# Second mixture of experts: ten batches by sorted slots and six densely, in place of twelve and four

## The chip, the cores and the metric

The kernel runs on one core of one Trainium2 chip. The metric is the device time of one execution in microseconds; the kernel before takes 2913.23 us, the median of three runs (2907.68 to 2916.18). A core has five engines with instruction streams of their own: TensorE (PE, matmuls), VectorE (DVE), ScalarE (ACT), GpSimd (POOL) and SyncE (SP). They wait for each other by semaphores. Data moves by DMA, which an engine issues on its queue; SP issues most here, and GpSimd issues the indirect ones (gathers and scatters by a list of rows).

## The reference, cut to what matters

A batch of 16 sequences of 256 tokens with 128 channels runs through six layers: a routed feed-forward, a retention, the same feed-forward again, a relative attention with a mixture of 32 experts, a plain attention, and the relative attention with the mixture a second time. The change concerns the last one. Its mixture is:

```python
x2 = _layernorm(src, ln2_g, ln2_b)
sel = jax.nn.sigmoid(x2 @ sel_w)                       # 32 experts
scores, idx = jax.lax.top_k(sel, K)                    # K = 4
gate = (jax.nn.one_hot(idx, E, dtype=sel.dtype) * scores[..., None]).sum(-2)
h = jax.nn.relu(jnp.einsum('bsd,edh->bseh', x2, keys)) # every expert
moe_out = jnp.einsum('bseh,ehd,bse->bsd', h, values, gate)
return src + moe_out
```

Each token so needs 4 of the 32 experts. Each expert is a pair of 128x128 matrices, `keys` and `values`, with a ReLU between. All is fp32.

## The kernel before, in words

The last relative attention goes batch by batch. Beside it, the class `Opening` selects the experts of each finished batch. For the first 12 batches (`SENT`) it makes a place for each of a token's four choices, in a region of `slots` in device memory sorted by expert, and GpSimd scatters the token's row there, eight indirect DMAs a batch (`send`, L2536). For the last 4 batches it only keeps the gates, a 256x32 array per batch that is zero but for the four chosen (`gate_left`, `gate_kept`), and the tokens themselves (`x2d`).

`last_mixture` (L3371) then has two halves.

In the rounds (`ROUNDS`, 32) the sorted slots go through the experts: SP loads four tiles of 128 slots (`load`, L3431), TensorE transposes them (`turn_x`, L3493), multiplies with the keys of each tile's expert (`hidden`, L3501), turns back (`turn_h`, L3510) and multiplies with the values (`output`, L3518); VectorE takes the results (`take_y`, L3628), and SP and ScalarE store them into the same slots (L3436). SP's queue is the order of the program: at step r it loads round r and stores part of round r-8. Gate arrays of a dense group are transposed in a round named in `TURNS` and stored to memory by SP (L3440). Two gate loads (L3448), 1 MB each, are put on the queue after the store of round 20, which is ahead of the loads of rounds 29 to 31. The rest of the gate loads come after all y stores have landed.

In the dense half, groups of 512 tokens (two batches) go through all 32 experts, one expert a step: TensorE multiplies 512 tokens with the keys (`keep`, L3540), VectorE clips at zero and weighs by the gate in one instruction (`weigh`, L3662), TensorE adds the product with the values into one PSUM bank (`add`, L3546). Four steps share a gate load; there are two gate buffers. `keep` runs two steps ahead of `add`. After 32 steps, ScalarE copies the sums, TensorE turns them (`turn_sums`, L3554), and VectorE adds them to x (`residual`, L3668).

Beside the dense steps the results of the sorted batches come home: GpSimd gathers, for each tile of 128 tokens, the four rows of its choices (`fetch`, L3696, an indirect DMA each), into a ring of 8 tiles; VectorE mixes them into x, eight instructions a batch (`mix`, L3644). Which step a mix follows stands in `MIXED`. A gather into a ring place that was used waits for the mix that frees it. SP stores finished groups of tokens to the output (L3451).

Of the kernel before, what the change touches and what calls it, by code (L numbers as in the profile page):

```python
# [30 lines left out]
TT = T // P  # L31
# [4 lines left out]
E1, TOPK = 32, 4  # L36
# [3 lines left out]
QUARTET = 4  # L40
REGION = E1 * SHARE + E1 * P
BEFORE = B // SORTS
SENT = 12
WIDE = SENT * T
EPS = 1e-5
SLOTS = 6
# [939 lines left out]
def retention(nc, tag, x_sb, k, io):  # L986
# [4 lines left out]
    with ExitStack() as ctx:  # L991
# [355 lines left out]
        def _(pool):  # L1347
# [15 lines left out]
            def small(s, n):  # L1363
# [22 lines left out]
                if i is not None:  # L1386
                    normal(i)
# [69 lines left out]
def relative_ffn(nc, tag, x_sb, k, w, io, ahead=None, then=None, out=None):  # L1457

    with ExitStack() as ctx:
        opening = Opening(nc, Pool_(nc, ctx, f"{tag}o"), k, w, io) if out is None else \  # L1460
            Opening(nc, Pool_(nc, ctx, f"{tag}o"), k, w, io, 1, SENT)
        with ExitStack() as pair:
# [878 lines left out]
class Opening:  # L2341
# [6 lines left out]
    def __init__(self, nc, a, k, w, io, sorts=SORTS, number=B):  # L2348
        self.nc, self.k, self.w, self.io, self.a = nc, k, w, io, a
        self.batches, self.before = number, number // sorts  # L2350
        self.share, self.offset = (SHARE, k.offset) if number == B else (WIDE, k.wide)
        if number < B:
            kept = B - number
            self.x2d = w.room[:, 8:8 + kept * TT, :].rearrange("p n c -> p (n c)")
            self.gates = w.room[:, 16, :].rearrange("p (n e) -> p n e", e=E1), w.room[:, 17, :].rearrange("p (n e) -> p n e", e=E1)
            self.left = w.room[:, 18, 0:TT * E1].rearrange("p (t e) -> p t e", e=E1)
        self.kv = a.sb("kv", [P, 2, E1, P])
        self.x2, self.x2s = a.sb("x2", [P, self.X2B, TT, C]), a.sb("x2s", [P, T])
        self.s1, self.nb = a.sb("s1", [P, TT, C]), a.sb("nb", [P, TT])
        self.stats, self.mv = a.sb("stats", [P, TT, 6]), a.sb("mv", [P, TT, 2])  # L2360
        self.veps, self.rstd = a.sb("veps", [P, TT]), a.sb("rstd", [P, TT])
        self.sel, self.best = a.sb("sel", [P, TT, E1]), a.sb("best", [P, TT, 8])
        self.half, self.row = w.half, w.row
        self.index, self.number = a.sb("index", [P, TT, 8], U32), a.sb("number", [P, TT, TOPK])
        self.one = a.sb("one", [P, TT, TOPK, E1])
        self.mask, self.sums = a.sb("mask", [P, TT, E1], BF16), a.sb("sums", [P, SORTS, E1], BF16)
        self.place, self.at = a.sb("place", [P, TT, E1]), a.sb("at", [P, TT, TOPK])
        self.over, self.count = a.sb("over", [E1, self.share // P]), a.sb("count", [E1, 1])
        self.spread, self.ends = a.sb("spread", [E1, P], BF16), a.sb("ends", [E1, 2 * E1], BF16)
        self.passed, self.width = a.sb("passed", [P, E1]), a.sb("width", [P, E1])  # L2370
        self.pair, self.table = a.sb("pair", [P, 2]), a.sb("table", [1, SORTS, 2 * P], I32)
        self.spare = a.sb("spare", [P, 2])
        (self.s1_stats, self.s1_aggr, self.s1_veps, self.s1_rstd, self.s1_minus, self.s1_shift, self.x2_ready, self.gate_step,
         self.mask_ready, self.counted, self.sums_ready, self.place_step, self.row_ready, self.table_step, self.table_turn,
         self.table_ready, self.fetched, self.gates_ready) = [a.sem(n) for n in (
             "s1_stats s1_aggr s1_veps s1_rstd s1_minus s1_shift x2_ready gate_step mask_ready counted sums_ready place_step row_ready "
             "table_step table_turn table_ready fetched gates_ready").split()]

        self.sent = [a.sem(f"sent{n}") for n in range(self.X2B)]
# [18 lines left out]
    def normal(self, act, i):  # L2398
        act.wait_ge(self.s1_shift, i + 1)
        if i >= self.X2B:  # L2400
            act.wait_ge(self.sent[i % self.X2B], i // self.X2B * self.DISPATCHED)
        for t in range(TT):
            self.nc.scalar.activation(self.x2[:, i % self.X2B, t, :], self.s1[:, t, :], ACT.Identity, scale=self.rstd[:, t:t + 1],
                                      bias=self.nb[:, t:t + 1]).then_inc(self.x2_ready, 1)
# [966 lines left out]
def last_mixture(nc, tag, x_sb, k, w, opening, out):  # L3371

    AHEAD, GB = 8, 8
    ROUNDS = (SENT * T * TOPK // P + E1) // QUARTET
    XB, YB, W = 8, 6, QUARTET * P
    LATE, SPLIT, LAG = B - 1, 3, 4
    NT = SENT * TT
    GROUP = W // P
    GROUPS = (B * TT - NT) // GROUP
    N = GROUPS * E1  # L3380
    LOADED, LB, HB, OUT_LAG = 4, 2, 3, 2
    with ExitStack() as ctx:
# [6 lines left out]
        kept, yt = a.sb("kept", [P, HB, W]), a.sb("yt", [P, W])  # L3389
        scratch = nc.dram_tensor(f"{tag}_gates", (GROUPS, E1, W), F32, kind="Internal").ap()  # L3390
        x_ps, h_ps, t_ps, y_ps = [a.ps(n, [P, 512]) for n in ("x_ps", "h_ps", "t_ps", "y_ps")]
        side, first = a.ps("side", [P, 512]), a.ps("first", [P, 512])
        spare = a.ps("spare", [P, 2, 512])
        kept_ps, sum_ps = [spare[:, 0, :], spare[:, 1, :], x_ps[:, :]], [first[:, :], y_ps[:, :]]
        (x_turned, xt_ready, h_made, h_ready, h_turned, ht_ready, y_made, y_ready, side_filled, side_taken, mixed,
         gt_stored, kept_made, kept_ready, kept_used, sum_ready, sum_turned, finished, stored) = [a.sem(n) for n in (
            "x_turned xt_ready h_made h_ready h_turned ht_ready y_made y_ready side_filled side_taken "
# [4 lines left out]
        fetched = [a.sem(f"fetched{n}") for n in range(GB)]  # L3402
        block = ctx.enter_context(nc.Block())
        TURN, SELECT, GATES = 1, 2, 3
        TURNS = {7: 0, 12: 1}
        MIXED = [6 * i + 10 for i in range(SENT)]
        x_t = x_sb[:, :, :]

        def all_sent(eng, batches):
# [10 lines left out]
        def _(sp):  # L3420
# [29 lines left out]
            def store_tokens(first):  # L3450
                sp.dma_start(out.rearrange("b (t p) c -> p (b t) c", p=P)[:, first:first + GROUP, :], x_t[:, first:first + GROUP, :])\  # L3451
                    .then_inc(stored, 16)

            def store_mixed(g):
                sp.wait_ge(mixed, (g + 1) * GROUP * TOPK)
                store_tokens(g * GROUP)

            for r in range(ROUNDS + AHEAD):
                if r < ROUNDS:
                    load(r)  # L3460
                if r >= AHEAD:
                    store(r - AHEAD)
                if r - AHEAD in TURNS:
                    store_gates(TURNS[r - AHEAD])
                if r - AHEAD == 20:
                    for q in range(LB):
                        load_gates(q)
            for n in range(YB):
                sp.wait_ge(y_out[n], 16 * QUARTET * len(range(n, ROUNDS, YB)))
            for q in range(LB, N // LOADED):  # L3470
                load_gates(q)
                if q >= 6 and q % 3 == 0:
                    store_mixed(q // 3 - 2)
            sp.wait_ge(finished, 1)
            store_tokens(NT)
            for g in range(4, NT // GROUP):
                store_mixed(g)
            sp.wait_ge(finished, 2)
            store_tokens(NT + GROUP)
            for n in range(LB):  # L3480
                sp.wait_ge(gate_in[n], 16 * (N // LOADED // LB))
            sp.wait_ge(stored, 16 * (B * TT // GROUP))
# [2 lines left out]
        def _(pe):  # L3485
# [57 lines left out]
            def add(n):  # L3543
                g, e = divmod(n, E1)
                pe.wait_ge(kept_ready, n + 1)
                nc.tensor.matmul(sum_ps[g], values[:, e * P:(e + 1) * P], kept[:, n % HB, :], start=(e == 0), stop=(e == E1 - 1))\  # L3546
                    .then_inc(kept_used, 1)

# [373 lines left out]
```

## Time and profile before

| what | value |
| --- | --- |
| median of three runs | 2913.23 us (2907.68 to 2916.18) |
| profiled execution | 2902.36 us |
| its span | 2900.6 us |
| mean granted TensorE clock | 0.933 of full speed |
| busy over the span: PE, DVE, ACT, POOL | 86%, 69%, 54%, 57% |

The last mixture stands at the end of the span, from about 2620 us on; the first dense matmul begins at 2735.20 us. A share of busy time is a mean over stages with different limits, so the stage is read by itself, in stretches and by the timeline of the engines. In a timeline a row may gather several instructions (x2), and square brackets give the idle time of the engine just before the row and what ended it. Some releasers carry names that can't be meant, as a DMA of a layer that had long ended; then the profile had no record of the event waited for.

### The profile page before, as it was taken

How to read it: one execution, taken by the hardware profiler on the slowest of the kernel's cores; microseconds unless marked ns; L12 is line 12 of the kernel's file. 1: busy time of each engine (PE TensorE's matmuls, PEld its weight loads, DVE VectorE, ACT ScalarE, POOL GpSimd, SP SyncE). 2: the span in 40 equal slices, each digit the busy share in tenths (PEclk: the TensorE clock that was granted, in tenths of full speed). 3: DMA queues.
4: the chain of work that ended last, by engine and by line, in shares of the span. 5: the costliest groups of instructions: out<-in, count | busy, mean ns of one | idle time of the engine just before them, and what ended most of it. 6: DMA issues, size and time to landing. Idle time of an engine off the chain costs nothing. (4 is left out here: it accounts for less than half of the span.)

```text
span 2900.6 us, 61594 instructions
## 1 busy us (share of the span) xinstructions
PE 2480.2 (86%) x20066; PEld 1961.8 (68%) x20066; DVE 2006.6 (69%) x4822; ACT 1564.2 (54%) x4621; POOL 1667.0 (57%) x2278
## 2 busy tenths in 40 slices
PE   7999798799979999999585658787999999997867
PEld 5888576588858777777474635454787777777623
DVE  5554587455468999999463466674889999985525
ACT  2333344233369888888421135566898888882100
POOL 4333564432256888888514356753668888870164
PEclk9999899899979999999786868999999999999979
DMA  3840565650022222223154465543222222224534
GB/s 114 337 163 1 114 138 115 275 218 1 1 65 48 59 56 58 60 55 110 47 161 119 113 134 99 114 100 62 45 47 59 60 59 60 60 95 130 175 121 158
DMA packets 260059, 290.44 MB, mean 100 GB/s; under 512 B 31474, under 2 KB 224242, under 8 KB 250514
## 3 DMA queue, kind: packets, MB, share of 16 engines
q1 hardware_dynamic: 210850, 241.37, 30.6%
q0 software_dynamic: 14336, 29.39, 3.8%
q10 hardware_dynamic: 34560, 15.74, 1.9%
q8 instruction: 167, 2.74, 0.4%
q14 instruction: 146, 1.20, 0.2%
HBM read 122.35 MB, written 159.71 MB: 97 GB/s over the span
## 5 line engine op out<-in xcount | busy, mean ns | idle before, releaser
L2844 ACT ACTIVATE f4a_pr<-f4a_sr,f4a_nm 128x256 f32<-128x256 f32 x512 | 239.1, 479 | 55.5 <-DVE f4a_nm L2910 54.4
L2844 ACT ACTIVATE f6a_pr<-f6a_sr,f6a_nm 128x256 f32<-128x256 f32 x512 | 238.9, 479 | 50.4 <-DVE f6a_nm L2910 50.2
L3046 POOL TENSOR_TENSOR f4a_rr<-a5b_room 128x256 f32<-128x256 f32 x256 | 198.4, 775 | 82.4 <-DVE a5b_room L2918 75.4
L3046 POOL TENSOR_TENSOR f6a_rr<-a5b_room 128x256 f32<-128x256 f32 x256 | 195.2, 763 | 78.3 <-DVE a5b_room L2918 71.2
L2027 DVE TENSOR_REDUCE a_nm<-a_sr 128x2 f32<-128x512 f32 x256 | 167.2, 684 | 90.3 <-PE a_sr L1747 79.5
L2918 DVE TENSOR_TENSOR a5b_room<-f6a_ur,f6l_turn 128x512 f32<-128x512 f32 x256 | 174.4, 682 | 32.0 <-PE f6a_ur L2701 30.3
L2918 DVE TENSOR_TENSOR a5b_room<-f4a_ur,f4a_turn 128x512 f32<-128x512 f32 x256 | 174.3, 681 | 31.2 <-PE f4a_ur L2701 29.6
L3696 POOL DMA_INDIRECT f6m_back<-slots,a5b_row x96 | 90.9, 947 | 170.3 <-DMA slots<-f6m_y 117.8
L2716 PE MATMUL f4a_sr<-f4a_pe_hi,f4a_rr_hi 128*128 128x256 f32 x512 | 188.0, 367 | 0.0
L2716 PE MATMUL f6a_sr<-f6l_pe_hi,f6a_rr_hi 128*128 128x256 f32 x512 | 187.7, 367 | 0.0
L2910 DVE TENSOR_REDUCE f4a_nm<-f4a_sr 128x2 f32<-128x512 f32 x256 | 174.8, 683 | 18.3 <-PE f4a_sr L2718 14.3
L2910 DVE TENSOR_REDUCE f6a_nm<-f6a_sr 128x2 f32<-128x512 f32 x256 | 175.0, 684 | 17.7 <-PE f6a_sr L2718 17.3
L2536 POOL DMA_INDIRECT slots<-f4o_x,a5b_row x128 | 128.1, 1001 | 59.8 <-DVE a5b_row L2528 35.9
L2713 PE MATMUL f4a_sr<-all_ks,all_qs 96*128 96x256 bf16 x512 | 143.4, 280 | 16.5 <-ACT f4a_pr L2844 14.3
L2713 PE MATMUL f6a_sr<-all_ks,all_qs 96*128 96x256 bf16 x512 | 143.3, 280 | 16.2 <-ACT f6a_pr L2844 14.1
L2728 PE MATMUL f4a_tr<-all_table,f4a_pr 128*128 128x128 f32 x1024 | 153.4, 272 | 2.8 <-ACT f4a_pr L2844 2.8
L2728 PE MATMUL f6a_tr<-all_table,f6a_pr 128*128 128x128 f32 x1024 | 153.6, 273 | 0.1
L3052 POOL TENSOR_TENSOR f6a_rr_lo<-f6a_rr,f6a_rr_hi 128x256 fp32r<-128x256 f32 x192 | 147.1, 766 | 0.9 <-ACT f6a_rr_hi L2883 0.9
L3052 POOL TENSOR_TENSOR f4a_rr_lo<-f4a_rr,f4a_rr_hi 128x256 fp32r<-128x256 f32 x192 | 146.3, 762 | 0.0
L2718 PE MATMUL f4a_sr<-f4a_pe_hi,f4a_rr_lo 128*128 128x256 f32 x512 | 145.1, 283 | 0.0
L2717 PE MATMUL f4a_sr<-f4a_pe_lo,f4a_rr_hi 128*128 128x256 f32 x512 | 144.7, 283 | 0.0
L2717 PE MATMUL f6a_sr<-f6l_pe_lo,f6a_rr_hi 128*128 128x256 f32 x512 | 144.7, 283 | 0.0
(607 smaller groups left out, 8306.3 us busy)
## 6 DMA issues: line engine op xcount, KB each, us to landing
slots<-f_zero SPq DMA_DIRECT2D x136, 512.0 KB
f6m_gate<-f6m_gates SPq DMA_DIRECT2D x16, 1024.0 KB
f4m_xr<-slots SPq DMA_DIRECT2D x192, 64.0 KB
slots<-f4m_y ACTq DMA_DIRECT2D x144, 64.0 KB
f6m_xr<-slots SPq DMA_DIRECT2D x128, 64.0 KB
r_scratch<-r_parts SPq DMA_DIRECT2D x32, 192.0 KB, 2.4
all_qs<-r_scratch SPq DMA_DIRECT2D x16, 384.0 KB, 4.9
all_ks<-r_scratch SPq DMA_DIRECT2D x16, 384.0 KB, 6.9
```

Source lines behind the costliest of these rows:

```text
L2027: nc.vector.tensor_reduce(nm[:, r // 2, t, at_:at_ + 2], sr[:, g % SB, :].rearrange("p (x s) -> p x s", x=2), AX.X, ALU.max, negate=True). ...
L2536: self.nc.gpsimd.indirect_dma_start(self.w.slots, bass.IndirectOffsetOnAxis(ap=self.row[:, i * TT + t, c:c + 1], axis=0), self.x2[:, i % s ...
L2713: nc.tensor.matmul(out, qs[0:ROWS, lead.buffer(b[0]), h, t * P:(t + 1) * P], ks[0:ROWS, lead.buffer(b[0]), h, :], start=True, stop=False)
L2716: nc.tensor.matmul(out, rr_hi[at], pe_hi[:, :], start=False, stop=False)
L2717: nc.tensor.matmul(out, rr_hi[at], pe_lo[:, :], start=False, stop=False)
L2718: mm = nc.tensor.matmul(out, rr_lo[at], pe_hi[:, :], start=False, stop=True)
L2728: mm = nc.tensor.transpose(ring.bank(b, n // 2)[:, o:o + P], pr[:, n % 4, x, st * P:(st + 1) * P], k.ident)
L2844: last = nc.scalar.activation(pr[:, n % 4, x, :], sr.bank(b, n)[:, x * T:(x + 1) * T], ACT.Exp, bias=nm[:, n % SB, x:x + 1], accum_out=zs[ ...
L2910: nc.vector.tensor_reduce(nm[:, n % SB, :], sr.bank(b, n).rearrange("p (x s) -> p x s", x=2), AX.X, ALU.max, negate=True).then_inc(nm_read ...
L2918: nc.vector.tensor_tensor(tmp[:, hs % 2, :, :], ur.bank(b, hs).rearrange("p (u t) -> p u t", u=2), turn[:, :, :], ALU.mult).then_inc(ur.em ...
L3046: nc.gpsimd.tensor_tensor(rr[:, hs % RAW, :], tmp[:, hs % 2, 0, :], tmp[:, hs % 2, 1, :], ALU.add)\
L3052: nc.gpsimd.tensor_tensor(rr_lo[:, hs % RRS, :], rr[:, hs % RAW, :], rr_hi[:, hs % RRS, :], ALU.subtract)\
```

## The change

`SENT` is 10 in place of 12, so 28 rounds in place of 32, 80 gathers in place of 96, ten mixes, three dense groups in place of two, 96 dense steps in place of 64, 24 gate loads in place of 16, and three gate arrays to turn and store. The mixes follow every eighth step from step 12 on, in place of every sixth from step 10. The first two gate loads are put on SP's queue at step `ROUNDS + 1`, behind the last row load. The third group's sums use the bank of the first. The stores to the output are put at other places between the gate loads. In `Opening` the token and gate arrays of six batches get more room, and the wait in `normal` counts only batches that were sent.

```diff
--- before.py
+++ after.py
@@ -40,7 +40,7 @@
 QUARTET = 4
 REGION = E1 * SHARE + E1 * P
 BEFORE = B // SORTS
-SENT = 12
+SENT = 10
 WIDE = SENT * T
 EPS = 1e-5
 SLOTS = 6
@@ -2352,8 +2352,8 @@
         if number < B:
             kept = B - number
             self.x2d = w.room[:, 8:8 + kept * TT, :].rearrange("p n c -> p (n c)")
-            self.gates = w.room[:, 16, :].rearrange("p (n e) -> p n e", e=E1), w.room[:, 17, :].rearrange("p (n e) -> p n e", e=E1)
-            self.left = w.room[:, 18, 0:TT * E1].rearrange("p (t e) -> p t e", e=E1)
+            self.gates = [w.room[:, 20 + n, :].rearrange("p (n e) -> p n e", e=E1) for n in range(kept // TT)]
+            self.left = w.room[:, 23, 0:TT * E1].rearrange("p (t e) -> p t e", e=E1)
         self.kv = a.sb("kv", [P, 2, E1, P])
         self.x2, self.x2s = a.sb("x2", [P, self.X2B, TT, C]), a.sb("x2s", [P, T])
         self.s1, self.nb = a.sb("s1", [P, TT, C]), a.sb("nb", [P, TT])
@@ -2398,7 +2398,7 @@
     def normal(self, act, i):
         act.wait_ge(self.s1_shift, i + 1)
         if i >= self.X2B:
-            act.wait_ge(self.sent[i % self.X2B], i // self.X2B * self.DISPATCHED)
+            act.wait_ge(self.sent[i % self.X2B], len(range(i % self.X2B, min(i, self.batches), self.X2B)) * self.DISPATCHED)
         for t in range(TT):
             self.nc.scalar.activation(self.x2[:, i % self.X2B, t, :], self.s1[:, t, :], ACT.Identity, scale=self.rstd[:, t:t + 1],
                                       bias=self.nb[:, t:t + 1]).then_inc(self.x2_ready, 1)
@@ -3391,7 +3391,7 @@
         x_ps, h_ps, t_ps, y_ps = [a.ps(n, [P, 512]) for n in ("x_ps", "h_ps", "t_ps", "y_ps")]
         side, first = a.ps("side", [P, 512]), a.ps("first", [P, 512])
         spare = a.ps("spare", [P, 2, 512])
-        kept_ps, sum_ps = [spare[:, 0, :], spare[:, 1, :], x_ps[:, :]], [first[:, :], y_ps[:, :]]
+        kept_ps, sum_ps = [spare[:, 0, :], spare[:, 1, :], x_ps[:, :]], [first[:, :], y_ps[:, :], first[:, :]]
         (x_turned, xt_ready, h_made, h_ready, h_turned, ht_ready, y_made, y_ready, side_filled, side_taken, mixed,
          gt_stored, kept_made, kept_ready, kept_used, sum_ready, sum_turned, finished, stored) = [a.sem(n) for n in (
             "x_turned xt_ready h_made h_ready h_turned ht_ready y_made y_ready side_filled side_taken "
@@ -3402,8 +3402,8 @@
         fetched = [a.sem(f"fetched{n}") for n in range(GB)]
         block = ctx.enter_context(nc.Block())
         TURN, SELECT, GATES = 1, 2, 3
-        TURNS = {7: 0, 12: 1}
-        MIXED = [6 * i + 10 for i in range(SENT)]
+        TURNS = {7: 0, 10: 1, 13: 2}
+        MIXED = [8 * i + 12 for i in range(SENT)]
         x_t = x_sb[:, :, :]
 
         def all_sent(eng, batches):
@@ -3462,21 +3462,22 @@
                     store(r - AHEAD)
                 if r - AHEAD in TURNS:
                     store_gates(TURNS[r - AHEAD])
-                if r - AHEAD == 20:
+                if r == ROUNDS + 1:
                     for q in range(LB):
                         load_gates(q)
             for n in range(YB):
                 sp.wait_ge(y_out[n], 16 * QUARTET * len(range(n, ROUNDS, YB)))
             for q in range(LB, N // LOADED):
                 load_gates(q)
-                if q >= 6 and q % 3 == 0:
-                    store_mixed(q // 3 - 2)
-            sp.wait_ge(finished, 1)
-            store_tokens(NT)
+                if q >= 10 and q % 4 == 2:
+                    store_mixed((q - 10) // 4)
+                if q == 14 or q == 22:
+                    sp.wait_ge(finished, q // 8)
+                    store_tokens(NT + (q // 8 - 1) * GROUP)
             for g in range(4, NT // GROUP):
                 store_mixed(g)
-            sp.wait_ge(finished, 2)
-            store_tokens(NT + GROUP)
+            sp.wait_ge(finished, GROUPS)
+            store_tokens(NT + (GROUPS - 1) * GROUP)
             for n in range(LB):
                 sp.wait_ge(gate_in[n], 16 * (N // LOADED // LB))
             sp.wait_ge(stored, 16 * (B * TT // GROUP))
@@ -3543,6 +3544,8 @@
             def add(n):
                 g, e = divmod(n, E1)
                 pe.wait_ge(kept_ready, n + 1)
+                if e == 0 and g >= 2:
+                    pe.wait_ge(sum_ready, g - 1)
                 nc.tensor.matmul(sum_ps[g], values[:, e * P:(e + 1) * P], kept[:, n % HB, :], start=(e == 0), stop=(e == E1 - 1))\
                     .then_inc(kept_used, 1)
 
```


Of SP, the end of the rounds. Before, the last store ahead of the gate loads and what follows (`f6m_xr` are a round's rows, `f6m_gate` the gate rows, `f6m_y` the results that are stored):

```order
1358 L3431 ISA
1359 L3431 DMA f6m_xr<-slots 128x128
1360 L3436 DMA slots<-f6m_y 128x128
1361 L3448 DMA f6m_gate<-f6m_gates 128x2048 x2
1362 L3415 TENSOR_LOAD f6o_table
1363 L3431 ISA
1364 L3431 DMA f6m_xr<-slots 128x128
```


and now:

```order
1347 L3431 ISA
1348 L3431 DMA f6m_xr<-slots 128x128
1349 L3431 ISA
1350 L3431 DMA f6m_xr<-slots 128x128
1351 L3436 DMA slots<-f6m_y 128x128 x3
1352 L3448 DMA f6m_gate<-f6m_gates 128x2048 x2
1353 L3436 DMA slots<-f6m_y 128x128 x6
```


The pair of gate loads stood ahead of three rounds' row loads and now stands behind the last of them, with three stores in between.

Of VectorE, the end of the program. Before (`f6m_kept` is a weighed product, `f6m_back` gathered rows, `f6m_t_ps` the turned sums):

```order
3559 L3644 SCALAR_TENSOR_TENSOR all_x<-f6m_back,a5b_half,all_x 128x128 x8
3560 L3662 SCALAR_TENSOR_TENSOR f6m_kept<-f6m_x_ps,f6m_gate 128x512
3561 L3662 SCALAR_TENSOR_TENSOR f6m_kept<-f6m_spare,f6m_gate 128x512 x2
3562 L3662 SCALAR_TENSOR_TENSOR f6m_kept<-f6m_x_ps,f6m_gate 128x512
3563 L3662 SCALAR_TENSOR_TENSOR f6m_kept<-f6m_spare,f6m_gate 128x512
3564 L3644 SCALAR_TENSOR_TENSOR all_x<-f6m_back,a5b_half,all_x 128x128 x24
3565 L3668 SCALAR_TENSOR_TENSOR all_x<-f6m_t_ps,all_x 128x512
```


and now:

```order
3551 L3665 SCALAR_TENSOR_TENSOR f6m_kept<-f6m_spare,f6m_gate 128x512
3552 L3647 SCALAR_TENSOR_TENSOR all_x<-f6m_back,a5b_half,all_x 128x128 x8
3553 L3665 SCALAR_TENSOR_TENSOR f6m_kept<-f6m_spare,f6m_gate 128x512
3554 L3665 SCALAR_TENSOR_TENSOR f6m_kept<-f6m_x_ps,f6m_gate 128x512
3555 L3665 SCALAR_TENSOR_TENSOR f6m_kept<-f6m_spare,f6m_gate 128x512 x2
3556 L3665 SCALAR_TENSOR_TENSOR f6m_kept<-f6m_x_ps,f6m_gate 128x512
3557 L3665 SCALAR_TENSOR_TENSOR f6m_kept<-f6m_spare,f6m_gate 128x512 x2
3558 L3665 SCALAR_TENSOR_TENSOR f6m_kept<-f6m_x_ps,f6m_gate 128x512
3559 L3665 SCALAR_TENSOR_TENSOR f6m_kept<-f6m_spare,f6m_gate 128x512 x2
3560 L3665 SCALAR_TENSOR_TENSOR f6m_kept<-f6m_x_ps,f6m_gate 128x512
3561 L3671 SCALAR_TENSOR_TENSOR all_x<-f6m_t_ps,all_x 128x512
```


Three mixes, 24 instructions, stood between the last weighing and the last residual; now the last mix stands eleven weighings before the end.

Of GpSimd, the end of the program, before against now:

```order
 L2390 TENSOR_TENSOR f6o_veps<-f6o_mv,all_half 128x2
 L2392 TENSOR_TENSOR f6o_rstd<-f6o_veps,all_half 128x2
 L2394 TENSOR_TENSOR f6o_veps<-f6o_mv,f6o_rstd 128x2
 L2396 TENSOR_TENSOR f6o_nb<-f6o_veps,all_half 128x2
-L3696 DMA f6m_back<-slots,a5b_row 128x128 x96
+L3699 DMA f6m_back<-slots,a5b_row 128x128 x80
```


The run of gathers keeps its place and is 16 shorter.

## Rows read from the trace of the kernel before

**Rows 1.** Timeline of TensorE, dense steps: start, us, engine, line, operation [idle before]

```profile
2739.57 1.02 PE L3546 MATMUL f6m_first<-f6m_kept,f6o_kv 128*128 128x512 f32 x2
...
2758.46 1.02 PE L3546 MATMUL f6m_first<-f6m_kept,f6o_kv 128*128 128x512 f32 x2
...
2796.19 1.44 PE L3546 MATMUL f6m_first<-f6m_kept,f6o_kv 128*128 128x512 f32 x2
...
2887.90 2.74 PE L3546 MATMUL f6m_y_ps<-f6m_kept,f6o_kv 128*128 128x512 f32 x6
...
2891.32 0.66 PE L3554 MATMUL f6m_t_ps<-all_table,f6m_yt 128*128 128x128 f32 x4 [0.69 <-ACT f6m_yt L3614]
```

**Rows 2.** Windows: stretch, length, busy us (count) of PE, PEld, DVE, ACT, POOL; clock, DMA, GB/s

```profile
2735.00:2758.00 23.00, 22.80 (x49) 10.01 (x50) 10.44 (x21) 0.00 (x0) 14.78 (x16) 0.93 0.44 149
2758.00:2797.00 39.00, 18.07 (x23) 6.09 (x22) 5.01 (x12) 0.00 (x0) 23.18 (x25) 0.56 0.30 96
2797.00:2817.00 20.00, 20.00 (x48) 8.86 (x47) 10.85 (x25) 0.00 (x0) 14.61 (x16) 1.00 0.64 216
2832.00:2863.00 31.00, 31.00 (x76) 13.69 (x74) 17.76 (x42) 0.27 (x1) 20.30 (x22) 1.00 0.60 202
```

**Rows 3.** Timeline of GpSimd: first, fortieth and forty-first gather of the last mixture

```profile
2738.65 1.04 POOL L3696 DMA_INDIRECT f6m_back<-slots,a5b_row  x1 [117.78 <-DMA slots<-f6m_y]
...
2787.55 0.94 POOL L3696 DMA_INDIRECT f6m_back<-slots,a5b_row  x1 [0.30 <-issue]
...
2797.82 0.94 POOL L3696 DMA_INDIRECT f6m_back<-slots,a5b_row  x1 [9.33 <-DVE all_x L3644]
```

**Rows 4.** Timeline of GpSimd and TensorE in the first mixture

```profile
1540.77 0.98 POOL L3354 DMA_INDIRECT f4m_back<-slots,a5b_row  x1 [55.95 <-DMA slots<-f4m_y]
...
1575.54 2.07 PE L3173 MATMUL f4m_h_ps<-f4o_kv,f4m_xt 128*128 x8 [19.24 <-DVE f4m_h L3262]
```

**Rows 5.** Timeline of VectorE in the second relative attention, the same step of four batches

```profile
2108.70 0.34 DVE L2973 RECIPROCAL f6a_rz<-f6a_zs 128x32 f32<-128x32 f32 x1
...
2143.59 0.34 DVE L2973 RECIPROCAL f6a_rz<-f6a_zs 128x32 f32<-128x32 f32 x1
...
2508.77 0.34 DVE L2973 RECIPROCAL f6a_rz<-f6a_zs 128x32 f32<-128x32 f32 x1
...
2545.32 0.34 DVE L2973 RECIPROCAL f6a_rz<-f6a_zs 128x32 f32<-128x32 f32 x1
```

**Rows 6.** Timeline of TensorE, the last rounds and the first dense matmul

```profile
2706.57 0.66 PE L3493 MATMUL f6m_x_ps<-all_table,f6m_xr 128*128 128x128 f32 x4 [1.19 <-DMA f6m_xr<-slots]
...
2717.74 1.11 PE L3493 MATMUL f6m_x_ps<-all_table,f6m_xr 128*128 128x128 f32 x4 [5.63 <-DMA f6m_xr<-slots]
...
2725.11 0.60 PE L3493 MATMUL f6m_x_ps<-all_table,f6m_xr 128*128 128x128 f32 x4
...
2735.20 3.44 PE L3540 MATMUL f6m_spare<-a5b_room,f6o_kv 128*128 128x512 f32 x4 [0.78 <-DVE f6m_y L3628]
```

**Rows 7.** Timeline of SyncE in the rounds

```profile
2679.98 1.88 SPq L3431 DMA_DIRECT2D f6m_xr<-slots  x4
...
2682.39 0.42 SPq L3440 DMA_DIRECT2D f6m_gates<-f6m_gt  x1
...
2683.49 1.91 SPq L3431 DMA_DIRECT2D f6m_xr<-slots  x4
...
2686.39 1.88 SPq L3431 DMA_DIRECT2D f6m_xr<-slots  x4
...
2707.95 0.92 SPq L3448 DMA_DIRECT2D f6m_gate<-f6m_gates  x2
```

**Rows 8.** Timeline of VectorE: the first mix, the last mixes, the last residual

```profile
2754.12 2.18 DVE L3644 SCALAR_TENSOR_TENSOR all_x<-f6m_back,a5b_half,all_x 128x128 f32<-128x128 f32 x8
...
2888.70 6.38 DVE L3644 SCALAR_TENSOR_TENSOR all_x<-f6m_back,a5b_half,all_x 128x128 f32<-128x128 f32 x24
...
2895.00 0.69 DVE L3668 SCALAR_TENSOR_TENSOR all_x<-f6m_t_ps,all_x 128x512 f32<-128x512 f32 x1
```


## The prediction

> **What bounds the kernel now.** I read first which engine is busy in each stretch of the last mixture (the only stage that the diff reshapes), then the rows of the engine that waits there, and last the engine whose work coincides with the waits.
>
> The stage has two halves. In the rounds, the sorted batches go through TensorE four tiles of 128 slots at a time. In the dense steps, TensorE does two 512-column matmuls a step, `keep` and `add`. From add(0) to add(11) eleven steps take 2758.46 - 2739.57 = 18.89 us, 1.717 us a step [rows 1], and TensorE is busy in 22.80 of 23 us at a granted clock of 0.93 [rows 2]: there the step's length is TensorE's own work. The next stretch is different: 39 us with 18.07 us of TensorE work and 5.01 us of VectorE work, clock 0.56, and GpSimd at 23.18 us, all of it gathers [rows 2]. add(16) begins at 2796.19 where five steps after 2758.46 would be 2767.05, so this stall costs 29.1 us [rows 1]. GpSimd's rows say what runs at that time: gathers every 1.25 us without a pause from 2738.65 to 2787.55, forty of them, then a pause of 9.33 us for a mix [rows 3]. Eight microseconds into that pause TensorE is back at its pace, and 20.00 of 20 us busy afterwards [rows 2]. DMA is not the scarce thing in the stall: its share is 0.30 there and 0.64 in the undisturbed stretch that follows [rows 2].
>
> The first mixture shows the same. Its gathers begin at 1540.77, and a `hidden` matmul at 1575.54 follows 19.24 us of idle TensorE [rows 4]. So I read it as: while GpSimd issues indirect DMAs back to back for more than some 20 us, a finished matmul is announced late, and VectorE, which needs the announcement, starts late. Gathers in bursts with pauses do nothing: from 2832 to 2863 TensorE is busy 31.00 of 31 us with 22 gathers beside it [rows 2].
>
> Over the whole dense half, 61 steps from add(0) at 1.717 us, with 0.4 us for one turning of sums, would reach add(61) at 2739.57 + 104.7 + 0.4 = 2844.7; it comes at 2887.90 [rows 1] (x2 in a row is one `add`, x6 the last three). The stalls cost 43.2 us in all, 29.1 in the first run of gathers and 14.1 in later ones.
>
> **The change part by part,** against the profiled execution's own 2902.36 us, which is 10.87 us under the median of 2913.23.
>
> Attention before the mixture. Two more batches take the dense selection and skip indices, places and eight scattered sends each (1 us of GpSimd a send). A batch without a dispatch beside it takes 2143.59 - 2108.70 = 34.89 us, one with it 2545.32 - 2508.77 = 36.55 [rows 5]. Twice the difference: -3.3 us. The bounds are zero, if the other engines fill the place, and twice as much, -6.6.
>
> Rounds. Four fall away (32 to 28). The fifth from the end begins at 2706.57, the last at 2725.11: -18.5 us [rows 6]. This stretch contains the row load that came late by 5.63 us [rows 6], right behind the two gate loads of 1 MB issued at 2707.95 [rows 7]. In the changed order these loads stand behind the last row load, so the remaining rounds keep their normal pace, and the wait goes with the four rounds. Is a new wait late next? The gate rows must be there for the first weighing, 2735.20 - 2725.11 = 10.1 us after the last round's start, plus the first `keep`. Two loads took at most 2717.74 - 2707.95 = 9.8 us from issue to the release of the row loads behind them, and are issued before the last round starts. They are hidden by some 2 us; were they late, the price is those few us. The third store of gates on SP costs a little: between loads of rows 2683.49 - 2679.98 = 3.51 us with a gate store, 2686.39 - 2683.49 = 2.90 without [rows 7], so +0.6 us, in the rounds that SP's issue paces. Sum -17.9; bounds -11 (four plain rounds at 2.90 with the wait still paid elsewhere) and -20.
>
> Dense steps. 96 in place of 64: 32 x 1.717 = +55.0 us, and one more turning of sums, +0.4. No bound below this in the trace: TensorE is full in the undisturbed stretches [rows 2]. The wait of the third group's first `add` for the copied first sums is free, since that copy is thirty steps old by then. Eight more gate loads lie under the steps as the first sixteen do: four steps are 6.9 us for 1 MB that a pair took under 9.8 us to bring.
>
> Tail. Before, 24 mix operations of three batches stand between the last weighing and the last residual, 2888.70 to 2895.00, while the transposes had been there since 2891.32 + 0.66 [rows 1, 8]. Now all ten mixes lie inside the steps and the residual follows the transposes: about 2892.05, -2.95 us.
>
> Without the stalls the sum is -3.3 - 17.9 + 55.4 - 2.95 = +31.3 us.
>
> Stalls. The mixes come every eight steps (13.7 us) instead of six (10.3 us), and there are 80 gathers for 96. A mix frees room for eight gathers, 10 us of GpSimd, so after the first run every burst of 8 ends before the next mix and pauses follow it: the second and third stall, 14.1 us, should go. The first run stays: the ring holds eight tiles, 32 gathers or 40 us, and the first mix, after step 12 instead of 10, still falls inside these 40 us (the first mix was at 2754.12 [rows 8], two steps on are 2757.6, 19 us after the first gather), so the run is 40 gathers again. Cost 29.1, bounds 20 (were the run 32 gathers only: ten us shorter) and nothing on one side, 43 to 56 (the stalls stay, or grow with the half again as many steps) on the other. Taken: 29.1, the row itself. The stall term is -14.1.
>
> Total +17.2: 2919.6 for a profiled execution, 2930 for the median.
>
> **The rivals.** Bounds for "no change" are 0.3% or 8.7 us, about what runs of this kernel can tell.
>
> *The stall is not paid again.* If the shifted mixes break the first run of gathers, or if its cause was something else in the first twelve steps, the 43.2 us vanish: 2902.4 + 31.3 - 43.2 = 2890.5, median 2901. Faster by 0.4%; it decides as soon as less than 3 us of stall is left, and is "same" up to 20 us. For it: bursts with pauses are harmless [rows 2]. Against: the ring's first 32 gathers depend on no mix.
>
> The Trainium skill ("SBUF — State Buffer", section "Who interferes with whom") says that DMA has ports of its own, and that a VectorE instruction with at most one SBUF input, outside its two-port modes, does not contend with GpSimd. The weighing reads PSUM and one SBUF tile, so by that rule gathers could not hold it, the stall would need another cause, and this rival's 2901 would be as good as mine. The trace here speaks against taking the rule as the whole story: TensorE, VectorE and DMA are all mostly idle while only GpSimd goes on [rows 2, 3], and again in another stage [rows 4].
>
> *The stalls stay or grow.* If 1-us pauses do not suffice, or the gate loads (half as many again) are what delays, 43 to 56 us are paid: 2902.4 + 31.3 + 0 to 13 = 2934 to 2947, median 2945 to 2957.
>
> *The gate move does nothing:* the wait moves to the first weighing, +5 us, 2935.
>
> **How the numbers follow.** My case with the small variant 0.60, no stall 0.15, stalls stay 0.17, something between the first two (20 us of stall or less, median 2913 to 2922) 0.08. Likeliest 2930, its own range 2920 to 2939. The 8-in-10 range runs from 2901 to 2948. Faster 0.15, same 0.15, slower 0.70.
>
> **What would show it.** 28 rounds with no TensorE wait over 2 us on a row load near their end; steps of 1.717 us; forty gathers back to back and beside their second half one stall of 25 to 35 us; bursts of eight, pauses of 3 us and no stall after; the last residual right behind the transposes. Wrong if the stall is missing, or if bursts of eight still hold TensorE.

## The result and the profile after

On one chip, 19 runs each: the kernel before 2907.68 us, the changed one 2923.83 us (medians; 2910.91 to 2929.78). The ratio is 1.0048, 95% interval [1.0036, 1.0060]: slower by 14 us by the ratio (the two medians are 16 us apart). The prediction had 2930 against a shown median of 2913.23, a ratio of 1.0058. The profiled execution has a span of 2918.2 us against 2900.6, 17.6 more.

The timeline of TensorE in the changed kernel (start, us, engine, line, operation, idle before) answers to [rows 1, 6]: the last round, the first `keep`, the first `add`, then a `keep` ahead of the stall, some adds around it and the end.

```profile
2705.24 0.60 PE L3494 MATMUL f6m_x_ps<-all_table,f6m_xr 128*128 128x128 f32 x4
...
2715.33 1.98 PE L3541 MATMUL f6m_spare<-a5b_room,f6o_kv 128*128 128x512 f32 x4 [0.79 <-DVE f6m_y L3631]
...
2718.01 1.02 PE L3549 MATMUL f6m_first<-f6m_kept,f6o_kv 128*128 128x512 f32 x2
...
2737.76 1.02 PE L3541 MATMUL f6m_x_ps<-a5b_room,f6o_kv 128*128 128x512 f32 x2
...
2740.33 1.02 PE L3549 MATMUL f6m_first<-f6m_kept,f6o_kv 128*128 128x512 f32 x2
...
2747.26 2.07 PE L3549 MATMUL f6m_first<-f6m_kept,f6o_kv 128*128 128x512 f32 x2 [5.06 <-DVE f6m_kept L3665]
...
2775.96 2.07 PE L3549 MATMUL f6m_first<-f6m_kept,f6o_kv 128*128 128x512 f32 x2 [3.92 <-DVE f6m_kept L3665]
...
2779.22 1.02 PE L3549 MATMUL f6m_first<-f6m_kept,f6o_kv 128*128 128x512 f32 x2
...
2908.85 2.74 PE L3549 MATMUL f6m_first<-f6m_kept,f6o_kv 128*128 128x512 f32 x6
...
2912.28 0.66 PE L3557 MATMUL f6m_t_ps<-all_table,f6m_yt 128*128 128x128 f32 x4 [0.69 <-ACT f6m_yt L3617]
```

The last round starts at 2705.24, and no wait for rows stands in the three rounds before it; the last, of 1.92 us, is at 2694.55. The first `keep` comes 19.87 us earlier than at 2735.20. The step is 1.717 us again: (2740.33 - 2718.01)/13. From add(13) at 2740.33 to add(18) at 2779.22 it takes 38.89 us where five steps are 8.59: one stall of 30.3 us, and after it none, down to the last adds.

What VectorE did meanwhile, the first mix, the weighings in the stall and the last residual (as [rows 8]):

```profile
2735.99 2.18 DVE L3647 SCALAR_TENSOR_TENSOR all_x<-f6m_back,a5b_half,all_x 128x128 f32<-128x128 f32 x8
...
2746.52 0.69 DVE L3665 SCALAR_TENSOR_TENSOR f6m_kept<-f6m_x_ps,f6m_gate 128x512 f32<-128x512 f32 x1 [7.71 <-DMA f4m_xr<-slots]
...
2756.32 0.69 DVE L3665 SCALAR_TENSOR_TENSOR f6m_kept<-f6m_spare,f6m_gate 128x512 f32<-128x512 f32 x1 [9.11 <-issue]
...
2767.52 0.69 DVE L3665 SCALAR_TENSOR_TENSOR f6m_kept<-f6m_spare,f6m_gate 128x512 f32<-128x512 f32 x1 [10.51 <-issue]
...
2775.22 0.69 DVE L3665 SCALAR_TENSOR_TENSOR f6m_kept<-f6m_x_ps,f6m_gate 128x512 f32<-128x512 f32 x1 [7.01 <-DMA f4m_xr<-slots]
...
2912.97 0.69 DVE L3671 SCALAR_TENSOR_TENSOR all_x<-f6m_t_ps,all_x 128x512 f32<-128x512 f32 x1 [3.23 <-PE f6m_t_ps L3557]
```

A weighing follows the one before by 8 to 11 us, and the `add` that waits for it starts right behind its end (2746.52 + 0.69 and 2747.26): the hand-over from VectorE to TensorE is prompt. The `keep` that the weighing at 2746.52 takes in is the one at 2737.76, over by 2738.8 as the profile has it (ends of matmuls are modelled there): the weighing starts some 8 us later. It is the hand-over from TensorE to VectorE that is late.

GpSimd in the same stretch (as [rows 3]):

```profile
2719.87 1.04 POOL L3699 DMA_INDIRECT f6m_back<-slots,a5b_row  x1 [99.37 <-issue]
...
2768.77 0.95 POOL L3699 DMA_INDIRECT f6m_back<-slots,a5b_row  x1 [0.30 <-issue]
...
2782.48 0.95 POOL L3699 DMA_INDIRECT f6m_back<-slots,a5b_row  x1 [12.76 <-DVE all_x L3647]
```

These are the first gather, the fortieth, and the forty-first after a pause of 12.76 us; the bursts of eight that follow have pauses of some 4 us between them. The mix at 2735.99 came in time to make the first run forty long, as forecast.

In windows (columns as in [rows 2]) the three parts are:

```profile
2715.00:2741.00 26.00, 25.67 (x60) 11.51 (x61) 12.00 (x23) 0.00 (x0) 16.21 (x17) 1.00 0.60 201
2741.00:2779.00 38.00, 15.59 (x19) 5.17 (x18) 4.05 (x6) 0.00 (x0) 21.75 (x23) 0.64 0.26 77
2779.00:2905.00 126.00, 126.00 (x301) 56.08 (x300) 69.77 (x147) 1.20 (x2) 37.83 (x40) 1.00 0.53 183
```

In the stall the granted clock is 0.64; for the 126 us after it TensorE is busy in all of them, with 40 gathers beside it in bursts of eight.

SP at the end of the rounds (as [rows 7]): the last row load and the two gate loads.

```profile
2701.59 1.88 SPq L3431 DMA_DIRECT2D f6m_xr<-slots  x4
...
2704.97 2.49 SPq L3448 DMA_DIRECT2D f6m_gate<-f6m_gates  x2
```

And the second relative attention (as [rows 5]), its second and its last batch, of the changed kernel:

```profile
2111.65 0.34 DVE L2973 RECIPROCAL f6a_rz<-f6a_zs 128x32 f32<-128x32 f32 x1
...
2609.86 0.33 DVE L2973 RECIPROCAL f6a_rz<-f6a_zs 128x32 f32<-128x32 f32 x1
```

and the last batch of the kernel before:

```profile
2610.22 0.33 DVE L2973 RECIPROCAL f6a_rz<-f6a_zs 128x32 f32<-128x32 f32 x1
```

The changed one starts 2.95 us later here (2111.65 against 2108.70), ahead of all that was changed, and ends 0.36 us earlier. So the 17.6 us of the spans are made up of +2.95 that doesn't belong to the change, -3.3 in attention, -19.5 from there to the first `keep`, +40.8 from the first `keep` to the last `add` (193.52 us in place of 152.70) and -3.3 in the tail. Without the first of these it is +14.7, near the 14 us of the ratio.

### The profile page after: what moved, and what is told of

Same layout as the page of the kernel before. It is cut to its first block and busy times, and to the rows that moved or that the text cites. A ratio compares the mean times of both kernels' runs of the same rounds, so it can differ in the third digit from the quotient of the medians.

```text
span 2918.2 us, 61477 instructions
## 1 busy us (share of the span) xinstructions
PE 2516.4 (86%) x20096; PEld 1974.7 (68%) x20096; DVE 2007.4 (69%) x4805; ACT 1566.0 (54%) x4619; POOL 1638.3 (56%) x2246
## 5 line engine op out<-in xcount | busy, mean ns | idle before, releaser
L3699 POOL DMA_INDIRECT f6m_back<-slots,a5b_row x80 | 75.8, 947 | 151.3 <-issue 121.9
```

## The experiments

Each kernel was run beside the kernel before on one chip; ratios are to that one. A useful measure inside a trace is the time from the first `keep` to the start of the last adds: 193.52 us in the changed kernel. With 96 steps and no stall it is 163.2, as two of the kernels below have it; what lies above is stall. For 64 steps the same without 32 steps of 1.717 us and one turning of sums (0.4) is 107.9, an estimate.

**Pauses between the gathers.** The decisive test: does the stall go when only the timing of gathers is changed?

```diff
 def fetch(n):                     # second mixture, GpSimd
     if n >= GB:
         pool.wait_ge(mixed, ...)
+    if n:
+        pool.wait_ge(kept_ready, 4 * n)
```

> The changed kernel, and GpSimd waits before each tile's four gathers until four more dense steps have been weighed, so 5 us of gathers are followed by a pause of about 1.9 us. Theory (gathers issued back to back for over some 20 us hold up the hand-over from TensorE to VectorE): the one stall of 30.3 us goes, 96 steps run at 1.717 us each, the span falls from 2918 to about 2888 us and the ratio to the kernel before from 1.005 to about 0.994. Rival (the stall comes from the gate loads or from the start of the dense half, gathers only happen to run beside it): the stall stays, ratio 1.005. Second rival (1.9 us of pause are too short): the stall is shorter but there, ratio 0.995 to 1.005.

Ratio 0.9956 [0.9939, 0.9972]. The stall is gone. TensorE's first `keep`, its only wait over half a microsecond in the dense steps, and the last adds are

```profile
2721.13 1.98 PE L3541 MATMUL f6m_spare<-a5b_room,f6o_kv 128*128 128x512 f32 x4 [0.79 <-DVE f6m_y L3631]
...
2746.84 1.12 PE L3549 MATMUL f6m_first<-f6m_kept,f6o_kv 128*128 128x512 f32 x2 [0.55 <-DVE f6m_kept L3665]
...
2885.15 2.74 PE L3549 MATMUL f6m_first<-f6m_kept,f6o_kv 128*128 128x512 f32 x6
```

That is 163.2 + 0.8 us, and the windows show TensorE full:

```profile
2745.00:2780.00 35.00, 34.45 (x82) 14.97 (x81) 18.97 (x40) 0.60 (x1) 18.48 (x21) 1.00 0.53 186
2780.00:2887.00 107.00, 107.00 (x257) 47.83 (x256) 57.87 (x120) 0.60 (x1) 43.96 (x45) 1.00 0.57 183
```

So the changed kernel loses 30 us to the timing of the first forty gathers and to nothing else: the same gathers, loads and matmuls are there. The ratio is 0.0016 above the expected 0.994; in this kernel's profile the rounds, which the edit doesn't touch, took 3 us longer, and whether that is the reason isn't shown.

> As the run before it, but GpSimd waits once per two tiles: bursts of eight gathers (10 us) with pauses of about 3.7 us, which is the pattern that later bursts of the changed kernel have. Theory: no stall, ratio about 0.994, the same as with bursts of four. Rival (the first steps of the dense half are sensitive in themselves): a stall of some 30 us stays, ratio 1.005.

The same wait before every second tile only (`n % 2 == 0`). Ratio 0.9966 [0.9950, 0.9983], a little above the expected 0.994; from first `keep` to last adds it takes 165.46 us, 2.3 us of stall. That stall is one wait, and GpSimd's rows say beside what:

```profile
2742.69 1.12 PE L3549 MATMUL f6m_first<-f6m_kept,f6o_kv 128*128 128x512 f32 x2 [1.99 <-DVE f6m_kept L3665]
```

```profile
2719.18 1.04 POOL L3701 DMA_INDIRECT f6m_back<-slots,a5b_row  x1 [102.44 <-issue]
...
2744.10 0.94 POOL L3701 DMA_INDIRECT f6m_back<-slots,a5b_row  x1 [5.12 <-DVE f6m_kept L3665]
```

The first pause comes only at 2739, behind sixteen gathers, since the eight weighings that the second burst waits for were done when the first burst ended. The eight bursts of eight that follow bring no wait. The rival that the first steps are sensitive in themselves falls.

> The changed kernel with a wait per four tiles: bursts of sixteen gathers (20 us), each followed by a pause of about 7.5 us. The stall began some 21 us after the first gather in both kernels. Theory (a run must last over about 20 us before it does harm, and the harm grows with what comes after): little or no stall per burst, at most 3 us each, span 2888 to 2903. Rival (harm grows in proportion to gathers in a burst): about 5 to 10 us for each of five bursts, span over 2910.

The same wait before every fourth tile. TensorE's first `keep` and last adds:

```profile
2721.36 1.98 PE L3541 MATMUL f6m_spare<-a5b_room,f6o_kv 128*128 128x512 f32 x4 [0.78 <-DVE f6m_y L3631]
...
2904.93 2.74 PE L3549 MATMUL f6m_first<-f6m_kept,f6o_kv 128*128 128x512 f32 x6
```

Between them lie 183.57 us: 20.4 us of stall in five bursts of sixteen, 4.1 each on average (2.1 to 6.1 by the starts of the adds). This kernel was run once. My "at most 3 each" was too low, and the span of 2914.3 is on the rival's side of 2910, but the harm does not grow in proportion: a burst of 10 us costs nothing, one of 20 us 4.1, one of 50 us 30.3.

**The mixes' places.** `MIXED` back to `6 * i + 10`.

> The changed kernel with a mix after every sixth dense step from step 10 on, as before, in place of every eighth from step 12: eight gathers (10 us) are allowed every 10.3 us, so nearly no pause follows a burst. Theory: the stalls beside later gathers come back, some 10 to 15 us more in all, ratio 1.008 to 1.010. Rival (the later stalls of the kernel before had another cause, and went because the groups are more): no change, ratio 1.005.

Ratio 1.0097 [1.0065, 1.0128], within the expected size, and at another place than I had said. GpSimd's first gather and the end of its first pause:

```profile
2729.51 1.04 POOL L3699 DMA_INDIRECT f6m_back<-slots,a5b_row  x1 [99.76 <-issue]
...
2803.69 0.94 POOL L3699 DMA_INDIRECT f6m_back<-slots,a5b_row  x1 [14.08 <-DVE all_x L3647]
```

Two mixes now fall into the first run, so it lasts from 2729.51 to 2789.6, 60 us, 48 gathers; 41.9 us of stall in all, of which later gathers have only some 3 us. So a mix every eight steps is worth 11.6 us here mainly by keeping the first run at forty gathers.

The second of these mixes also says something of VectorE:

```profile
2773.29 0.69 DVE L3665 SCALAR_TENSOR_TENSOR f6m_kept<-f6m_spare,f6m_gate 128x512 f32<-128x512 f32 x1 [10.51 <-issue]
2773.90 2.18 DVE L3647 SCALAR_TENSOR_TENSOR all_x<-f6m_back,a5b_half,all_x 128x128 f32<-128x128 f32 x8
```

In the middle of the stall, right behind a weighing that came late, its eight instructions take the usual 2.18 us, though each waits for a gather or for another of VectorE's own. So VectorE isn't slow in the stall; what starts late there are the instructions that wait for TensorE.

**The gate loads.**

```diff
-                if r == ROUNDS + 1:
+                if r - AHEAD == ROUNDS - 12:   # ahead of the last three row loads again
                     for q in range(LB):
                         load_gates(q)
```

> The changed kernel with the first two gate loads put back ahead of the last three row loads. Theory: one of the last rounds waits 5 to 6 us for its rows as in the kernel before, the first dense matmul comes 5 to 6 us later, ratio 1.0065 to 1.007. Rival (the gate move only shifted that wait, 2 MB have to come at some point before the dense half): no change, ratio 1.005.

Ratio 1.0088 [1.0065, 1.0111], more than the expected 1.0065 to 1.007, against 1.0048 [1.0036, 1.0060]: the move is worth 1.5 to 22 us by these intervals. The trace has

```profile
2705.75 1.11 PE L3494 MATMUL f6m_x_ps<-all_table,f6m_xr 128*128 128x128 f32 x4 [5.53 <-DMA f6m_xr<-slots]
...
2722.53 1.98 PE L3541 MATMUL f6m_spare<-a5b_room,f6o_kv 128*128 128x512 f32 x4 [0.78 <-DVE f6m_y L3631]
...
2917.96 2.74 PE L3549 MATMUL f6m_first<-f6m_kept,f6o_kv 128*128 128x512 f32 x6
```

Here the wait of 5.53 us is back, and the stall is 32.2 us. From the last batch of attention to the first `keep` this kernel takes 111.4 us, the eight kernels with the same rounds and the loads behind take 105.5 to 109.4: 2 to 6 us. The rest of the ratio's excess isn't explained. Alone, in the kernel before:

> The kernel before (twelve batches sorted, four dense) with only the gate loads moved behind the last row load. Theory: the wait of 5.6 us of round 29 for its rows goes and nothing takes its place, ratio to the kernel before about 0.998. Rival (the wait moves to the first weighing): no change, ratio 1.000.

Ratio 0.9984 [0.9969, 0.9999], as expected. In its profile the wait is gone and the first `keep` comes at 2729.03, but the dense half is longer, 160.69 us in place of 152.70. GpSimd's first gather and the end of its first pause say why:

```profile
2733.52 1.04 POOL L3696 DMA_INDIRECT f6m_back<-slots,a5b_row  x1 [111.33 <-DMA slots<-f6m_y]
...
2809.20 0.94 POOL L3696 DMA_INDIRECT f6m_back<-slots,a5b_row  x1 [15.63 <-DVE all_x L3644]
```

The first run lasts 60 us, forty-eight gathers, with the mixes after the same steps as in the kernel before. So in this profile something did take the wait's place: the second mix, at 2779.14, fell into the first run.

**What it is about the gathers.** Each gather became a plain copy of 128 consecutive rows on the same GpSimd queue. This kernel and the next were run once each.

> The changed kernel with each gather replaced by a plain copy of 128 consecutive rows of the slots on the same GpSimd queue, so the mixed values are others than the reference's: as many transfers of the same size, without a list of rows. Theory A (what GpSimd does to make up the descriptors of a list holds up the hand-over): copies are cheaper for GpSimd and the stall is gone or far under 30 us, span about 2890. Theory B (any run of transfers issued by GpSimd, or their traffic, does it): a stall of some 30 us stays, span about 2918.

From first `keep` to last adds it takes 163.21 us, so there is no stall; the span is 2898.4. But the first run lasted 17.29 us only, so the copies were cut in two:

> The changed kernel with plain copies in place of the gathers, each copy split into two of 64 rows, so the mixed values are others than the reference's. The first run of plain copies lasted 17.29 us, less than the 21 us after which the stall of gathers began; here it has 64 copies at about 0.54 us, some 35 us. Theory A (the list of rows is what does harm): still no stall, first keep to last add 163 to 165 us. Theory B (any back-to-back issue by GpSimd over 20 us): a stall of 10 us or more, 175 us or more.

It takes 163.21 us again. GpSimd's row and the windows of the same stretch:

```profile
2718.18 57.63 POOL L3701 DMA_DIRECT2D f6m_back<-slots  x112 [100.89 <-DMA slots<-f6m_y]
```

```profile
2718.00:2776.00 58.00, 58.00 (x137) 25.70 (x136) 29.14 (x59) 0.60 (x1) 57.63 (x112) 1.00 0.62 209
```

There are 112 copies back to back for 57.63 us, as much data per pair of copies as a gather has, and TensorE is busy 58.00 of 58.00 us. So neither GpSimd's issuing as such nor the traffic does the harm, but something that comes with a list of rows. What that is, a plain copy can't tell: its rows lie side by side in memory, and GpSimd spends 0.51 us on it where a gather takes 0.95.

**Is ten and six needed for it?** The kernel before, with the gate loads behind, and its gathers begun eight per seven dense steps, mixes after every seventh:

> As the run before it, and the gathers paced: GpSimd begins the next two tiles (eight gathers, 10 us) every seven dense steps (12 us) up to step 63, the rest freely, and a mix follows every seventh step from step 12. Theory: 64 steps without a stall end near 2841 us and then the gathers are the bound: the last 24 run from about 2841 to 2871 us, the mixes and the store end the program at about 2881 us, ratio 0.993, so ten and six would not be needed. Rival (2 us of pause do not suffice): stalls of 10 to 40 us, ratio 0.997 to 1.005.

Ratio 0.9950 [0.9934, 0.9967], between the theory's 0.993 and the rival's 0.997, with some 6 us of stall left. The gathers are the bound then, as expected: the last one starts at 2881.02, 30 us after the last adds. And eight per six steps, mixes as before:

```diff
 def fetch(n):                     # second mixture, kernel before
     if n >= GB:
         pool.wait_ge(mixed, ...)
+    if n and n % 2 == 0 and n < 22:
+        pool.wait_ge(kept_ready, 6 * (n // 2))
```

> The kernel before (twelve and four) with the gate loads behind the last row load, and eight gathers begun every six dense steps (10.3 us) in place of as early as the ring allows; mixes after the same steps as before. There is 0.3 us of pause after 10 us of gathers, unless steps are late, which then lengthens the pause by itself. Theory: the long stall of 29 us can't build up, some stalls as beside the later gathers of the kernel before stay (5 to 7 us per 24 gathers, 15 to 25 us in all), the gathers end about 2860 to 2875 us, ratio 0.987 to 0.993. Rival (0.3 us of pause are as good as none): the same 43 us as before, ratio 0.998.

Ratio 0.9934 [0.9914, 0.9955], at the upper end of what was expected. TensorE's rows:

```profile
2731.19 1.98 PE L3540 MATMUL f6m_spare<-a5b_room,f6o_kv 128*128 128x512 f32 x4 [0.78 <-DVE f6m_y L3628]
...
2764.26 2.07 PE L3546 MATMUL f6m_first<-f6m_kept,f6o_kv 128*128 128x512 f32 x2 [5.71 <-DVE f6m_kept L3662]
...
2840.64 2.07 PE L3546 MATMUL f6m_y_ps<-f6m_kept,f6o_kv 128*128 128x512 f32 x2 [2.52 <-DVE f6m_kept L3662]
...
2857.71 2.74 PE L3546 MATMUL f6m_y_ps<-f6m_kept,f6o_kv 128*128 128x512 f32 x6
```

From first `keep` to last adds this is 2857.71 - 2731.19 = 126.52 us in place of 152.70, 18.6 us of stall. The first run is 24 gathers long here (30 us, a pause of 8.03 us ends it) and costs 9.5 us. A late step holds the next gathers back, so a stall ends itself after 2 to 6 us. With pauses, twelve and four is not behind ten and six: 0.9934 and 0.9956, intervals that overlap.

**The first mixture,** which the changed kernel leaves as it was, by the same means, on top of the first experiment's wait (`y_ready` in place of `kept_ready`, three rounds a tile for tiles 1 to 6; three mixes in the rounds, five behind):

> The changed kernel with a wait before each tile's gathers as in the first run, and the first mixture treated in the same way: there tiles 1 to 6 wait for three more rounds each (8 us for 5 us of gathers), the mixes in the rounds are three in place of four and come every sixth round, five in place of four follow beside the next layer's start. Theory: rounds 33 to 47 of the first mixture no longer wait 10 to 20 us for hand-overs, its gathers end 15 to 26 us earlier, ratio 0.987 to 0.991. Rival (the first mixture is bound by its 64 gathers of 1.25 us whatever their order): no further gain, ratio 0.995.

Ratio 0.9910 [0.9890, 0.9930]. The end of its rounds in this kernel,

```profile
1540.00:1570.00 30.00, 24.86 (x201) 23.79 (x200) 17.00 (x30) 6.48 (x9) 8.60 (x9) 0.94 0.60 166
1570.00:1605.00 35.00, 28.49 (x241) 26.61 (x239) 22.28 (x42) 7.01 (x9) 14.24 (x16) 1.00 0.62 166
```

and in the kernel before:

```profile
1540.00:1570.00 30.00, 8.32 (x59) 7.43 (x57) 3.50 (x6) 1.55 (x2) 22.22 (x24) 0.63 0.42 110
1570.00:1605.00 35.00, 15.95 (x87) 14.79 (x88) 10.95 (x22) 3.11 (x4) 15.56 (x17) 0.60 0.36 96
```

TensorE does in 65 us what took until about 1664 before. But the last gather comes at 1660.64, as in the kernel before (1659.49): forty of the 64 gathers now run behind the rounds, nearly alone, and most of the gain is given back there. The expected earlier end of gathers did not come. A gain did: the last mix ends at 1673.8 us, against 1683.4 in the kernel before. There the rounds held VectorE until 1669.5 and four mixes followed; here the rounds end by 1613 and three mixes are left for after the gathers.

> The kernel before (twelve and four) with the gate loads behind the last row load, the second mixture's gathers begun eight per six steps and the first mixture's paced as in the run before. If both gains add: 0.9934 x (0.991 / 0.9956) = 0.989. Rival (the first mixture's gain belongs to that run, not to the pacing): 0.993.

Median 2877.37 us against 2904.0, ratio 0.9902 [0.9883, 0.9921]: near the 0.989 that two gains added would give, and the rival's 0.993 is outside. It is the lowest ratio of all, though its interval overlaps that of the run ahead of it. Both beat both kernels.

## Why the prediction was right

*Attention*, -3.3: measured -3.3 (536.3 us from the first to the last batch became 533.1, and over all profiles 535.3 to 536.6 with twelve sorted batches stand against 532.7 to 533.3 with ten; by the rows above 2610.22 - 2108.70 = 501.5 against 2609.86 - 2111.65 = 498.2).

*Rounds*, -17.9 within -20 and -11: measured -19.5. The wait for rows went and did not come back at the first weighing; the gate loads, issued by 2704.97 + 2.49, were in time. The close hit is partly luck: the same rounds took 105.5 to 109.4 us in eight profiles, and this one's is the shortest; against the same 125.0 of the kernel before the others give -16 to -19. The rival that "the gate move does nothing" falls: with the loads put back the wait comes back, and with only the loads moved in the kernel before it goes (ratio 0.9984, an interval that ends just under 1).

*Dense steps*, +55.4, *stalls*, -14.1: measured +40.8 together, 41.3 forecast. The step is 1.717 us. One stall of 30.3 us stayed (29.1 forecast), beside the second half of a run of forty gathers; the later ones went. That gives back 43.2 - 30.3 = 12.9 us. The other 1.7 are a term that the forecast lacks: from the first `keep` to the first `add` it is 2.68 us in place of 4.37, at a granted clock of 1.00 from 2715 to 2720 where the kernel before had 0.66 from 2735 to 2740. The forecast's reason, that bursts of eight with pauses do nothing, is what the pauses and the changed kernel itself show. The window that it rests on, 2832 to 2863 of the kernel before, shows it for eight only: the sixteen gathers from 2846.28 on brought waits of 5.9 us, and these begin at 2864, just behind the window. The sum hit the profiled execution (2919.6 forecast, 2920.0 measured) within half a microsecond partly by luck: a start later by 2.95 us made good for the rounds' extra 1.6, the dense half's 0.5 and the tail's 0.4.

*Tail*, -2.95: measured -3.3. The residual at 2912.97 follows the transposes of 2912.28 within 0.1 us of their end.

*The rivals.* "The stall is not paid again" and "the stalls stay or grow" both fell. In the second there is something, though: the outcome hung on the place of the second mix, which the prediction doesn't look at. With mixes every six steps it fell into the first run, and 48 gathers and some 39 us beside them were paid; in the kernel before with only the gate loads moved the same happened. Here it came at 2780.03, some 10 us after the fortieth gather.

The cause is shown in part. That the gathers' timing makes the stall, and that plain copies don't, the experiments show. The condition "more than some 20 us" is the length at which harm sets in (4.1 us for a run of 20 us), not a free allowance. That "a finished matmul is announced late" is a reading: what the rows show is that instructions which wait for TensorE start late. They are not VectorE's alone. In the first mixture of the kernel before, ScalarE takes what TensorE's transposes write, and both rows stand beside the first gathers of [rows 4]:

```profile
1543.24 0.60 PE L3165 MATMUL f4m_x_ps<-all_table,f4m_xr 128*128 128x128 f32 x4
```

```profile
1554.30 0.78 ACT L3232 ACTIVATE f4m_xt<-f4m_x_ps,all_ln 128x512 f32<-128x512 f32 x1 [12.30 <-issue]
```

ScalarE starts 10 us after the transposes are over; the matmuls that it also waits for were over earlier.

The Trainium skill ("SBUF — State Buffer", section "Who interferes with whom") gives no way in which DMA or GpSimd could hold a VectorE instruction with at most one SBUF input, outside its two-port modes. The trace doesn't speak against this as a rule on ports, since a weighing in the stall takes its usual 0.69 us; but it doesn't cover what is late here, the start of what waits for TensorE.

Open: whether the matmul's last write, its signal or the signal's receipt is late, by which path a list of rows does it, and why VectorE's hand-overs to TensorE stay prompt. No run separates these.

## What to carry to other kernels

When a stretch has several engines idle and one issuing indirect DMAs without a pause, change the timing of those DMAs before their number: one wait in GpSimd's program was worth 24 us by the spans and 27 by the ratios, more than the whole change cost. Moving work from a stage that can stall to one that can't is paid at that work's full price (55 us here) and gives back only the stall that really goes (13 us). And where a ring lets an issuer run ahead, a wait on the consumer's progress keeps its bursts short and lets a stall end itself.

## What the runs showed of the hardware

The cost of a run of gathers by its length, from the runs above (a gather each 1.25 us): eight, 10 us, nothing; sixteen, 20 us, 2.1 to 6.1 us, 4.1 on average; twenty-four, 30 us, 9.5 us; forty, 50 us, 30.3 us; forty-eight, 60 us, about 39 us. From twenty-four on nearly each further microsecond is lost. Plain copies cost GpSimd 0.54 us each (128 rows; 0.51 for 64) and hold up nothing in 57.63 us. In the first mixture of the kernel before, where TensorE hands over four times a round (once to ScalarE, three times to VectorE), VectorE waits 6.62 and 6.45 us even beside bursts of eight, at 1600.54 and 1621.90; why eight do harm there and none here isn't shown.
